# The experts sublayer of a six-sublayer decoder: gate logits started in the attention's last steps, first-layer products ahead of the gates, bias and output by batch

## The chip, the cores and the metric

The kernel runs on one core of one Trainium2 chip. The metric is the device time in microseconds of one execution, as the median of several runs; a smaller time is better.

## What is computed

Eight batch elements of 256 tokens with 128 channels pass through six sublayers, each followed by a layer norm. The change touches the end of the fifth (a cross attention) and the sixth, a mixture of eight experts of which each token uses two:

```python
def _L1_ffn_ref(x, Wg, bg, W1, b1, W2, b2, gamma, beta):
    logits = jnp.einsum('bsd,de->bse', x, Wg) + bg
    topk_vals, topk_idx = jax.lax.top_k(logits, TOP_K)          # TOP_K = 2 of 8 experts
    topk_w = jax.nn.softmax(topk_vals, axis=-1)
    h = jax.nn.relu(jnp.einsum('bsd,edf->bsef', x, W1) + b1)    # 128 -> 256
    eo = jnp.einsum('bsef,efd->bsed', h, W2) + b2               # 256 -> 128
    sel = jnp.take_along_axis(eo, topk_idx[..., None], axis=2)
    mixed = jnp.sum(sel * topk_w[..., None], axis=2)
    y = mixed + x
    ...
    return gamma * (y - mu) * jax.lax.rsqrt(var + LN_EPS) + beta
...
x = _layernorm(x + _L1_xattn_ref(x, ctx_1024, ctx_1024, ...), axis=-1)
x = _layernorm(x + _L1_ffn_ref(x, ...), axis=-1)
```

## The kernel before

Each engine runs its own program, one sublayer after the other; semaphores are the only order between engines. `X` holds the tokens as 16 tiles of 128 tokens (two tiles, `NT`, to a batch element), `xT` the same turned, so that channels lie on partitions. `env.ps` is PSUM, eight banks of 512 words.

**The attention's end** (class `CrossAttention`). PE's loop over 64 steps ends with two `value_half`, and then for the last element: `turn_mixed` (line 2067, 4 transposes), `turn_context` (line 2074, 2 transposes) and `project_out` (line 2080, 2 products of two instructions each). Between them ACT copies (`copy_mixed` line 2150, `copy_context` line 2157) and DVE divides (2209, 2211), adds (2222) and takes moments (131, 136). POOL finishes the norm: `root_pool` (148, 150) and `apply` (156), which writes `X` and raises `x_done[4]` by one for each element.

**The experts, up to the gates** (class `Experts`). `Turned.pe` (line 581) turns each element of `X` by two transposes as its `x_done` comes, through banks 0 and 1, and ACT copies it to `xT` (line 588). When all eight are there PE makes the logits of 16 tiles (line 2294, 32 instructions). DVE then runs the gates as one chain (2371 to 2392): top two by MAX8 and FIND_INDEX8, one-hot masks, and a softmax of two by ACT's exponential (2344). PE turns the gates tile by tile (2299), ACT copies them (2347), PE multiplies them by `b2` (2303), and DVE adds `X` (2396): that starts the accumulators `acc`.

**The experts' products.** For each element and expert, `hidden` (line 2315) is W1's product in two halves, into bank 0 or 1; ACT applies bias and relu (2357); `result` (line 2325) is W2's product into one of four banks; DVE adds it to `acc`, scaled by the token's gate (2427). PE runs `hidden` two experts ahead of `result`. `elements` writes the first two and the last two elements out and puts the four in between into a loop of two; ACT and POOL use the loop of `pairs`. Behind experts 1, 3 and 5 of the next element DVE does one of the three steps of `finish`: moments; apply, gamma, beta, the residual (156, 2410, 2412, 2414) and moments again; the last norm, which raises `x_done[5]`. POOL takes the roots.

**The end.** SP waits for all eight `x_done[5]` and stores all of `X` with one DMA (line 2498). The weights of the experts (`w6`, one DMA at line 2495) are loaded during the attention, just ahead of the maxima that its first step needs.

## Time and profile before

| | us |
|---|---|
| median of 3 runs | 748.71 |
| lowest and highest | 748.63 and 752.01 |
| the profiled execution | 750.57 |
| its span in the trace | 748.8 |

Engine busy shares over the span are 80% for PE, 54% for DVE, 37% for ACT and 29% for POOL; the mean granted clock of TensorE is 0.843 of full speed. In all rows times are microseconds from the start of the span, `L12` is line 12 of the kernel, and a clock of 1.00 is 2.4 GHz and 0.50 is 1.2 GHz. PE is the engine's products, PEld its weight loads, which overlap them. A product of 32-bit numbers is two instructions in the trace, a transpose is one.

### The profile page before, as it was taken

The page shows a single profiled execution, that of the slowest core. Times are in us where ns is not written, and L with a number is a line of the kernel's source. Part 1 is how long each engine was busy: PE and PEld are TensorE (multiplying, and loading weights), DVE is VectorE, ACT ScalarE, POOL GpSimd, SP SyncE. Part 2 cuts the span into 40 slices and gives each one's busy share as a digit, 9 for nine tenths or more (in the row PEclk, how much of TensorE's full clock was granted, in tenths as well). Part 3 has the DMA queues.
Part 4 walks back from the last instruction along what each step waited for, and adds up shares of the span by engine and source line. Part 5 has one row for each costly group of instructions (what it writes and reads, how often), then busy time and mean ns, then how long its engine had stood idle before and what let it go on. Part 6 is the DMA issues. An engine that isn't in the chain of part 4 may idle for free. (4 is left out here: it accounts for less than half of the span.)

```text
span 748.8 us, 14961 instructions
## 1 busy us (share of the span) xinstructions
PE 598.0 (80%) x5824; PEld 432.0 (58%) x5824; DVE 406.7 (54%) x1084; ACT 276.5 (37%) x598; POOL 219.6 (29%) x376
## 2 busy tenths in 40 slices
PE   5899997729985288958999495388998859999993
PEld 5687876415553156626887381133333548999992
DVE  2457667161877025553556466678883133556555
ACT  0332222231442223333444143166777413444441
POOL 1022332512353546462344251012234200011111
PEclk9999999575976579967999586599899757999997
DMA  9100000100000200001012505724300000000001
GB/s 323 44 1 1 0 1 1 33 0 22 3 3 2 71 0 0 1 22 44 3 46 84 88 1 147 231 45 72 62 4 3 1 1 0 1 1 1 0 1 56
DMA packets 25711, 26.57 MB, mean 35 GB/s; under 512 B 1584, under 2 KB 23344, under 8 KB 25008
## 3 DMA queue, kind: packets, MB, share of 16 engines
q1 hardware_dynamic: 25648, 25.69, 12.7%
q8 instruction: 44, 0.72, 0.4%
q14 instruction: 19, 0.16, 0.1%
HBM read 17.89 MB, written 7.54 MB: 34 GB/s over the span
## 5 line engine op out<-in xcount | busy, mean ns | idle before, releaser
L2202 DVE TENSOR_REDUCE arena<-ps 128x4 f32<-128x1024 f32 x64 | 76.7, 1220 | 19.5 <-PE ps L2018 18.9
L2357 ACT ACTIVATE arena<-ps,arena 128x256 f32<-128x256 f32 x128 | 53.7, 470 | 66.1 <-PE ps L2315 66.1
L2142 ACT ACTIVATE arena<-ps 128x1024 f32<-128x1024 f32 x64 | 64.7, 1023 | 33.2 <-PE ps L2040 32.2
L2325 PEld LDWEIGHTS ps<-arena 128*128 128x128 f32 x512 | 67.1, 192 | 3.3
L148 POOL TENSOR_TENSOR arena<-arena,w 128x2 f32<-128x2 f32 x48 | 9.4, 196 | 202.5 <-DVE arena L136 202.3
L2315 PE MATMUL ps<-xT,arena 128*128 128x256 f32 (+1 forms) x256 | 68.2, 392 | 0.0
L2325 PE MATMUL ps<-arena 128*128 128x128 f32 x512 | 67.2, 275 | 0.0
L2427 DVE SCALAR_TENSOR_TENSOR arena<-ps,arena 128x128 f32<-128x128 f32 (+1 forms) x128 | 39.1, 345 | 46.4 <-PE ps L2325 44.8
L317 PE MATMUL ps<-xT,arena 128*128 128x256 f32 (+3 forms) x256 | 61.0, 399 | 1.1 <-ACT arena L412 1.1
L317 PEld LDWEIGHTS ps<-xT,arena 128*128 128x128 f32 x256 | 50.9, 202 | 8.5 <-ACT arena L412 1.5
L2315 PEld LDWEIGHTS ps<-xT,arena 128*128 128x128 f32 x256 | 45.6, 198 | 4.3 <-issue 0.2
L156 POOL TENSOR_SCALAR X<-arena 128x128 f32<-128x128 f32 x48 | 37.7, 794 | 28.8 <-ACT arena L143 27.2
L2057 PE MATMUL ps<-arena 128*32 128x256 f32 x512 | 42.7, 408 | 0.3 <-ACT arena L2142 0.3
L2040 PE MATMUL ps<-arena 51*128 51x256 bf16 x256 | 26.9, 291 | 15.9 <-DMA arena<-arena 15.3
L2018 PE MATMUL ps<-arena 48*128 48x256 bf16 x256 | 29.5, 319 | 10.6 <-DVE arena L2202 6.7
L150 POOL TENSOR_TENSOR arena<-arena,w 128x2 f32<-128x2 f32 x48 | 33.5, 697 | 3.9 <-POOL arena L148 0.2
L412 ACT ACTIVATE arena<-ps,arena 128x256 f32<-128x256 f32 x32 | 15.0, 473 | 41.8 <-PE ps L317 41.8
L2040 PEld LDWEIGHTS ps<-arena 51*128 51x128 bf16 x256 | 7.6, 96 | 39.4 <-DMA arena<-arena 17.2
L581 PE MATMUL ps<-w,X 128*128 128x128 f32 x80 | 19.0, 374 | 13.8 <-ACT xT L588 8.6
L131 DVE BATCH_NORM_STATS2 arena<-arena 128x6 f32<-128x128 f32 (+1 forms) x112 | 27.1, 284 | 4.4 <-POOL arena L728 2.2
L1209 ACT ACTIVATE arena<-ps,arena 128x256 f32<-128x256 f32 x32 | 12.5, 474 | 45.7 <-PE ps L1176 45.7
L1218 DVE TENSOR_TENSOR arena<-arena,ps 128x512 f32<-128x512 f32 x8 | 5.5, 687 | 40.2 <-PE ps L1169 40.2
(305 smaller groups left out, 1198.0 us busy)
## 6 DMA issues: line engine op xcount, KB each, us to landing
arena<-a_stacks SPq DMA_DIRECT2D x32, 192.0 KB, 4.6
a_stacks<-arena SPq DMA_DIRECT2D x8, 384.0 KB, 2.8
arena<-in_w SPq DMA_DIRECT2D x1, 2260.0 KB, 10.3
a_stacks<-arena SPq DMA_DIRECT2D x8, 256.0 KB, 2.9
arena<-in_w SPq DMA_DIRECT2D x1, 1221.0 KB, 7.2
xT<-in_xT SPq DMA_DIRECT2D x1, 1024.0 KB, 6.8
arena<-in_taps SPq DMA_DIRECT2D x1, 1024.0 KB, 8.8
ctxT<-in_ctxT SPq DMA_DIRECT2D x1, 1024.0 KB, 13.4
```

The lines of the kernel that those rows point to most:

```text
L150: pool.tensor_tensor(self.rstd[:, p, :], self.lnv[:, p, :], self.env.w0("minus_half"), ALU.pow).then_inc(self.rooted, 1)
L156: ins = dve.tensor_scalar(out(k), y[:, k, :], self.mv[:, p, k, 0:1], self.rstd[:, p, k:k + 1], ALU.subtract, ALU.mult)
L317: ins = pe.matmul(out[:, late:], self.taps[:, tap, j * P:(j + 1) * P], env.xT[:, b * T:(b + 1) * T - late], start=(late == 0), stop=(tap = ...
L2018: ins = pe.matmul(PS[:, k + i, c * T:(c + 1) * T], self.QS[self.place(i), slot, r, c * P:(c + 1) * P], self.KS[self.place(i), slot, r, :], ...
L2040: ins = pe.matmul(PS[:, k + i, c * T:(c + 1) * T], self.KS[rows(i), slot, r, c * P:(c + 1) * P], self.QS[rows(i), slot, r, :], start=True, ...
L2057: ins = pe.matmul(PS[A_COLS * m:A_COLS * (m + 1), misc(b), f * T:(f + 1) * T], self.V[:, b % PAIR, c, A_QUAD * f + m, A_COLS * j:A_COLS * ...
L2142: act.activation(self.E[:, Q % 2, 2 * (r % 2):2 * (r % 2) + 2, :, :], PS[:, k:k + 2, :].rearrange("p i (c t) -> p i c t", c=NT), ACT.Exp, ...
L2202: dve.tensor_reduce(mx[:, :, :, r], PS[:, k:k + 2, :].rearrange("p i (c k) -> p i c k", c=NT), AX.X, ALU.max).then_inc(self.mx_done, 1)
L2315: ins = pe.matmul(PS[:, e % 2, j * T:(j + 1) * T], w("W1")[:, c:c + P], x, start=True, stop=True)
L2325: ins = pe.matmul(PS[:, 2 + e % E_BANKS, k * P:(k + 1) * P], self.h[:, e % 4, j, k * P:(k + 1) * P], w("W2")[:, c:c + P], start=(j == 0), ...
L2357: ins = act.activation(self.h[:, n % 4, j, :], PS[:, n % 2, j * T:(j + 1) * T], ACT.Relu, bias=w("b1")[:, c:c + 1])
L2427: ins = dve.scalar_tensor_tensor(out=acc[:, k, :], in0=PS[:, 2 + e % E_BANKS, k * P:(k + 1) * P], scalar=gate[:, k, e:e + 1], in1=acc[:, k ...
```

## The change

In PE's program the turns and the logits of elements 0 to 4 and the turn of element 5 are put among the last steps of the attention, in a fixed order; ACT's copies likewise. The logits of element 5 open the experts. `hidden` and `result` products start then; the turns and logits of elements 6 and 7 come behind results 1 to 3. The gates are computed in two parts: 12 tiles first, and 4 tiles behind mix 3; ACT's exponentials stand behind relu 2 and relu 6. All gates of 16 tiles and 8 experts, 128 columns, are turned by one transpose behind result 8, and copied by one ACT instruction. `b2` is laid out anew, as 128 rows by four blocks of 128 columns with zeros between, so that a product of 32 rows picks one tile's eight experts; this `base` product is made once for each element, behind expert 1 of the next one, into bank 6 or 7. The first expert of an element starts from `X` itself in place of `acc`. `finish` adds the base, and forms gamma, root, beta and residual by four SCALAR_TENSOR_TENSOR, with `X + beta` made by POOL beforehand. The loops are written out. SP stores each element as its `x_done[5]` comes.

```diff
@@ -2105,9 +2105,21 @@
                     project_out(b - 1)
         value_half(A_PAIRS - 2)
         value_half(A_PAIRS - 1)
+        self.next.turn(pe, 0)
+        self.next.turn(pe, 1)
         turn_mixed(B - 1)
+        pe.wait_ge(self.y_done, B - 1)
+        self.next.logits(pe, 0)
+        self.next.turn(pe, 2)
+        self.next.logits(pe, 1)
         turn_context(B - 1)
+        self.next.turn(pe, 3)
+        self.next.logits(pe, 2)
         project_out(B - 1)
+        self.next.turn(pe, 4)
+        self.next.logits(pe, 3)
+        self.next.turn(pe, 5)
+        self.next.logits(pe, 4)
@@ -2174,7 +2186,13 @@
             if r == 5 and b:
                 copy_context(b - 1)
         copy_mixed(B - 1)
+        self.next.turned_copy(act, 0)
+        self.next.turned_copy(act, 1)
+        self.next.turned_copy(act, 2)
         copy_context(B - 1)
+        self.next.turned_copy(act, 3)
+        self.next.turned_copy(act, 4)
+        self.next.turned_copy(act, 5)
@@ -2245,9 +2263,14 @@
 E_EXP, E_HID = 8, 256
 E_BANKS = 4
 E_HALVES = E_HID // P
+E_FIRST = 6
+E_ROWS = 32
 class Experts(Sublayer):
+    R_BANK, LG_BANK, T_BANK, BASE_BANK = 2, 6, 7, 6
+    G_STEPS = 11
...
+    def turn_bank(self, b):
+        return b % PAIR if b < E_FIRST else self.T_BANK
+    def turn(self, pe, b):
+        env = self.env
+        pe.wait_ge(env.x_done[self.index - 1], b + 1 if b < E_FIRST else B)
+        if b >= PAIR:
+            pe.wait_ge(self.turned.ready, self.turned.base + b - 1)
+        if b == B - 1:
+            pe.wait_ge(self.turned.ready, self.turned.base + b)
+        for k in range(NT):
+            ins = pe.transpose(env.ps[:, self.turn_bank(b), k * P:(k + 1) * P], env.X[:, b * NT + k, :], env.ident)
+        ins.then_inc(self.turned.up, 1)
+    def turned_copy(self, act, b):
+        env = self.env
+        act.wait_ge(self.turned.up, self.turned.base + b + 1)
+        act.activation(env.xT[:, b * T:(b + 1) * T], env.ps[:, self.turn_bank(b), 0:T], ACT.Copy).then_inc(self.turned.ready, 1)
+    def logits(self, pe, b):
+        env = self.env
+        if b == 0:
+            pe.wait_ge(env.w_in[self.index + 1], 16)
+        if b >= E_FIRST:
+            pe.wait_ge(self.g_step, 1)
+        pe.wait_ge(self.turned.ready, self.turned.base + b + 1)
+        for t in range(b * NT, (b + 1) * NT):
+            ins = pe.matmul(env.ps[:, self.LG_BANK, t * E_EXP:(t + 1) * E_EXP], env.xT[:, t * P:(t + 1) * P], self.w("Wg"),
+                            start=True, stop=True)
+        ins.then_inc(self.lg_up, 1)
...
+        def bias(b):
+            if b >= PAIR:
+                pool.wait_ge(self.z_done, 3 * (b - 1))
+            pool.tensor_tensor(self.xb[:, b % PAIR, :, :], env.X[:, NT * b:NT * (b + 1), :],
+                               w("beta").unsqueeze(1).broadcast_to([P, NT, P]), ALU.add).then_inc(self.xb_done, 1)
+        bias(0)
+        bias(1)
+        for b in range(B):
+            self.inner.root_pool(pool, b, b % PAIR)
+            self.tail.root_pool(pool, b, b % PAIR)
+            if b + PAIR < B:
+                bias(b + PAIR)
...
+        def hidden(n):
+            b, e = divmod(n, E_EXP)
+            if n >= 2:
+                pe.wait_ge(self.h_act, n - 1)
             for j in range(E_HALVES):
                 c = (e * E_HALVES + j) * P
...
+                ins = pe.matmul(PS[:, n % 2, j * T:(j + 1) * T], w("W1")[:, c:c + P], env.xT[:, b * T:(b + 1) * T],
+                                start=True, stop=True)
             ins.then_inc(self.h_up, 1)
...
+        def result(n):
+            e = n % E_EXP
+            pe.wait_ge(self.h_act, n + 1)
+            if n >= E_BANKS:
+                pe.wait_ge(self.mixed, n - E_BANKS + 1)
             for k in range(NT):
                 for j in range(E_HALVES):
                     c = (e * E_HALVES + j) * P
...
+                    ins = pe.matmul(PS[:, self.R_BANK + n % E_BANKS, k * P:(k + 1) * P], self.h[:, n % 4, j, k * P:(k + 1) * P],
                                     w("W2")[:, c:c + P], start=(j == 0), stop=(j == E_HALVES - 1))
             ins.then_inc(self.o_up, 1)
...
+        def turn_gates():
+            pe.wait_ge(self.turned.ready, self.turned.all)
+            pe.wait_ge(self.g_step, 2 * self.G_STEPS)
+            pe.transpose(PS[:, self.T_BANK, 0:P], self.gate[:, :, :].rearrange("p t e -> p (t e)"), env.ident).then_inc(self.g_turned, 1)
+        def base(b):
+            rows = slice(E_ROWS * (b // 2), E_ROWS * (b // 2 + 1))
+            if b == 0:
+                pe.wait_ge(self.g_rows, 1)
+            if b >= PAIR:
+                pe.wait_ge(self.z_done, 3 * (b - PAIR) + 1)
+            for k in range(NT):
+                m = (b * NT + k) % 4
+                ins = pe.matmul(PS[:, self.BASE_BANK + b % PAIR, k * P:(k + 1) * P], self.gT[rows, :],
+                                w("b2")[rows, m * P:(m + 1) * P], start=True, stop=True)
+            ins.then_inc(self.base_up, 1)
+        self.logits(pe, E_FIRST - 1)
+        hidden(0)
+        hidden(1)
+        for n in range(B * E_EXP):
+            b, e = divmod(n, E_EXP)
+            if n + 2 < B * E_EXP:
+                hidden(n + 2)
+            result(n)
+            if n == 1:
+                self.turn(pe, E_FIRST)
+            if n == 2:
+                self.logits(pe, E_FIRST)
+                self.turn(pe, B - 1)
+            if n == 3:
+                self.logits(pe, B - 1)
+            if n == E_EXP:
+                turn_gates()
+            if e == 1 and b:
+                base(b - 1)
+            if n == B * E_EXP - 3:
+                base(B - 1)
...
+        def relu(n):
+            e = n % E_EXP
+            act.wait_ge(self.h_up, n + 1)
+            if n >= 4:
+                act.wait_ge(self.o_up, n - 3)
+            for j in range(E_HALVES):
+                c = e * E_HALVES + j
+                ins = act.activation(self.h[:, n % 4, j, :], PS[:, n % 2, j * T:(j + 1) * T], ACT.Relu, bias=w("b1")[:, c:c + 1])
+            ins.then_inc(self.h_act, 1)
+        def exponential(n, tiles):
+            act.wait_ge(self.g_step, self.G_STEPS * n + 3)
+            act.activation(self.col[:, 1, tiles], self.col[:, 0, tiles], ACT.Exp).then_inc(self.g_exp, 1)
+        for n in range(B * E_EXP):
+            relu(n)
+            if n == 2:
+                exponential(0, slice(0, E_FIRST * NT))
+            if n == 3:
+                self.turned_copy(act, E_FIRST)
+            if n == 4:
+                self.turned_copy(act, B - 1)
+            if n == 6:
+                exponential(1, slice(E_FIRST * NT, TILES))
+            if n == E_EXP + 1:
+                act.wait_ge(self.g_turned, 1)
+                act.activation(self.gT[:, :], PS[:, self.T_BANK, 0:P], ACT.Copy).then_inc(self.g_rows, 1)
...
+        def gates(n, first, end):
+            def step(ins, k):
+                ins.then_inc(self.g_step, 1)
+                dve.wait_ge(self.g_step, self.G_STEPS * n + k)
+            N = end - first
+            at = slice(first, end)
+            bc = lambda a: a.unsqueeze(2).broadcast_to([P, N, E_EXP])
+            col = lambda i: self.col[:, i, at]
+            dve.wait_ge(self.lg_up, end // NT)
+            step(dve.tensor_tensor(self.lg[:, at, :], PS[:, self.LG_BANK, first * E_EXP:end * E_EXP].rearrange("p (t e) -> p t e", t=N),
+                                   w("bg").unsqueeze(1).broadcast_to([P, N, E_EXP]), ALU.add), 1)
...
+        def mix(n):
+            b, e = divmod(n, E_EXP)
+            dve.wait_ge(self.o_up, n + 1)
+            if e:
+                dve.wait_ge(self.mixed, n)
+            for t in range(b * NT, (b + 1) * NT):
+                k = t % NT
+                ins = dve.scalar_tensor_tensor(out=self.acc[:, t, :], in0=PS[:, self.R_BANK + n % E_BANKS, k * P:(k + 1) * P],
+                                               scalar=self.gate[:, t, e:e + 1], in1=self.acc[:, t, :] if e else env.X[:, t, :],
+                                               op0=ALU.mult, op1=ALU.add)
+            ins.then_inc(self.mixed, 1)
+        def finish(b, step):
...
+            acc = self.acc[:, b * NT:(b + 1) * NT, :]
             if step == 0:
...
+                dve.wait_ge(self.mixed, E_EXP * (b + 1))
+                dve.wait_ge(self.base_up, b + 1)
+                dve.tensor_tensor(acc, acc, PS[:, self.BASE_BANK + p, 0:T].rearrange("p (k c) -> p k c", k=NT),
+                                  ALU.add).then_inc(self.z_done, 1)
+                dve.wait_ge(self.z_done, 3 * b + 1)
+                self.inner.moments(dve, acc, b, p)
             elif step == 1:
...
+                dve.wait_ge(self.inner.rooted, 2 * b + 2)
+                dve.wait_ge(self.xb_done, b + 1)
+                for k in range(NT):
+                    ins = dve.scalar_tensor_tensor(out=z[:, k, :], in0=acc[:, k, :], scalar=self.inner.mv[:, p, k, 0:1], in1=w("gamma"),
+                                                   op0=ALU.subtract, op1=ALU.mult)
+                ins.then_inc(self.z_done, 1)
+                dve.wait_ge(self.z_done, 3 * b + 2)
+                for k in range(NT):
+                    ins = dve.scalar_tensor_tensor(out=z[:, k, :], in0=z[:, k, :], scalar=self.inner.rstd[:, p, k:k + 1],
+                                                   in1=self.xb[:, p, k, :], op0=ALU.mult, op1=ALU.add)
+                ins.then_inc(self.z_done, 1)
+                dve.wait_ge(self.z_done, 3 * b + 3)
                 self.tail.moments(dve, z, b, p)
             else:
                 self.tail.apply(dve, lambda k: env.x_tile(b * NT + k), z, b, p, env.x_done[self.index])
...
+        gates(0, 0, E_FIRST * NT)
+        for n in range(B * E_EXP):
+            b, e = divmod(n, E_EXP)
+            mix(n)
+            if n == 3:
+                gates(1, E_FIRST * NT, TILES)
+            if b and e in (1, 3, 5):
+                finish(b - 1, e // 2)
         for step in range(3):
...
+            finish(B - 1, step)
@@ -2494,9 +2595,11 @@
                         sp.wait_ge(env.x_done[n - 2], B)
                     sp.dma_start(buf, d[f"w{n + 1}"]).then_inc(env.w_in[n + 1], 16)
                 layer.sp(sp)
-            sp.wait_ge(env.x_done[layers[-1].index], B)
-            sp.dma_start(out.rearrange("(t p) c -> p t c", p=P), env.X[:, :, :]).then_inc(stored, 16)
-            sp.wait_ge(stored, 16)
+            for b in range(B):
+                sp.wait_ge(env.x_done[layers[-1].index], b + 1)
+                sp.dma_start(out.rearrange("(t p) c -> p t c", p=P)[:, NT * b:NT * (b + 1), :],
+                             env.X[:, NT * b:NT * (b + 1), :]).then_inc(stored, 16)
+            sp.wait_ge(stored, 16 * B)
@@ -2611,7 +2714,8 @@
     w6, l6 = pack([
         ("Wg", i["L1_ffn_Wg"]), ("bg", rows(i["L1_ffn_bg"])), ("W1", i["L1_ffn_W1"].transpose(1, 0, 2)),
         ("b1", cols(i["L1_ffn_b1"])), ("W2", i["L1_ffn_W2"].reshape(E_EXP * E_HALVES, P, P).transpose(1, 0, 2)),
-        ("b2", i["L1_ffn_b2"]), ("gamma", rows(i["L1_ffn_gamma"])), ("beta", rows(i["L1_ffn_beta"])),
+        ("b2", np.where(np.arange(P)[:, None, None] // E_EXP % 4 == np.arange(4)[None, :, None],
+                        np.tile(i["L1_ffn_b2"], (P // E_EXP, 1))[:, None, :], 0.0)), ("gamma", rows(i["L1_ffn_gamma"])), ("beta", rows(i["L1_ffn_beta"])),
         ("iota", rows(np.arange(E_EXP))),
     ])
     x, ctx = i["x"].reshape(B * T, P), i["ctx_1024"].reshape(B * T, P)
```

## Rows read from the trace of the kernel before

**Rows 1.** Stretches: us, then each engine's busy us (instructions), clock, DMA share, GB/s.

```profile
585.40:595.10 9.70, 6.66 (x29) 4.12 (x26) 2.18 (x9) 4.01 (x11) 5.42 (x9) 0.64 0.00 0
595.10:602.20 7.10, 7.00 (x32) 6.90 (x32) 0.00 (x0) 1.27 (x1) 0.00 (x0) 0.50 0.00 0
602.20:608.65 6.45, 0.00 (x0) 0.00 (x1) 5.99 (x59) 0.21 (x1) 0.00 (x0) 0.50 0.00 1
608.65:612.20 3.55, 3.54 (x16) 1.88 (x16) 0.00 (x0) 0.00 (x0) 0.00 (x0) 0.53 0.00 0
612.20:614.30 2.10, 0.01 (x1) 0.01 (x1) 0.00 (x0) 2.02 (x4) 0.00 (x0) 1.00 0.00 0
614.30:620.40 6.10, 6.10 (x32) 5.88 (x32) 0.00 (x0) 0.00 (x0) 0.00 (x0) 0.59 0.01 3
620.40:626.60 6.20, 6.20 (x22) 5.12 (x22) 2.48 (x4) 2.31 (x6) 0.00 (x0) 0.57 0.00 0
626.60:735.70 109.10, 109.08 (x750) 102.63 (x748) 63.14 (x231) 51.34 (x123) 12.39 (x28) 1.00 0.00 1
```

**Rows 2.** Timeline of PE, the experts' products: start, us, engine, line, operation, count.

```profile
620.41 5.44 PE L2315 MATMUL ps<-xT,arena 128*128 128x256 f32 x12
626.58 1.03 PE L2315 MATMUL ps<-xT,arena 128*128 128x256 f32 x4
...
731.98 1.03 PE L2315 MATMUL ps<-xT,arena 128*128 128x256 f32 x4
732.84 2.84 PE L2325 MATMUL ps<-arena 128*128 128x128 f32 x24
```

**Rows 3.** Timeline of all engines, the attention's last element; idle time in brackets.

```profile
584.34 1.07 PE L2057 MATMUL ps<-arena 128*32 128x256 f32 x16
585.48 0.60 ACT L2150 ACTIVATE arena<-ps 128x512 f32<-128x512 f32 x1 [1.19 <-PE ps L2057]
586.13 0.66 PE L2067 MATMUL ps<-w,arena 128*128 128x128 f32 x4 [0.72 <-ACT arena L2150]
587.70 0.44 PE L2074 MATMUL ps<-w,arena 128*128 128x128 f32 x2 [0.91 <-DVE arena L2211]
588.17 0.38 ACT L2157 ACTIVATE arena<-ps 128x256 f32<-128x256 f32 x1 [2.09 <-PE ps L2074]
588.61 1.23 PE L2080 MATMUL ps<-arena 128*128 128x128 f32 x4 [0.47 <-ACT arena L2157]
589.63 1.06 PE L581 MATMUL ps<-w,X 128*128 128x128 f32 x4
592.34 1.57 POOL L156 TENSOR_SCALAR X<-arena 128x128 f32<-128x128 f32 x2
```

**Rows 4.** Stretches as in rows 1, around changes of the clock.

```profile
346.00:350.00 4.00, 3.08 (x43) 2.32 (x43) 1.60 (x4) 1.98 (x7) 0.00 (x0) 0.90 0.00 0
574.00:575.00 1.00, 0.00 (x0) 0.00 (x0) 0.33 (x3) 0.00 (x0) 0.69 (x3) 1.00 0.03 7
588.00:589.00 1.00, 0.53 (x4) 0.39 (x3) 0.00 (x0) 0.38 (x1) 0.49 (x1) 0.56 0.00 0
```

**Rows 5.** Timeline of DVE, the tail behind PE's last product.

```profile
735.42 1.31 DVE L2427 SCALAR_TENSOR_TENSOR arena<-ps,arena 128x128 f32<-128x128 f32 x4
...
738.68 0.60 DVE L156 TENSOR_SCALAR arena<-arena 128x128 f32<-128x128 f32 x2 [1.07 <-POOL arena L150]
...
740.69 0.49 DVE L131 BATCH_NORM_STATS2 arena<-arena 128x6 f32<-128x128 f32 x2
```

**Rows 6.** DMA issues: operation, queue, count, KB each, median us to landing.

```profile
arena<-in_w SPq DMA_DIRECT2D x1, 2260.0 KB, 10.3
a_stacks<-arena SPq DMA_DIRECT2D x8, 128.0 KB, 2.6
out<-X SPq DMA_DIRECT2D x1, 1024.0 KB, 5.1
```

**Rows 7.** Timeline of PE where the attention's exponent products begin.

```profile
483.34 0.61 PE L2040 MATMUL ps<-arena 51*128 51x256 bf16 x4 [7.30 <-DMA arena<-arena]
```

More of the change, by code:

```diff
@@ L2324, in result @@
                     c = (e * E_HALVES + j) * P
-                    ins = pe.matmul(PS[:, 2 + e % E_BANKS, k * P:(k + 1) * P], self.h[:, e % 4, j, k * P:(k + 1) * P],
+                    ins = pe.matmul(PS[:, self.R_BANK + n % E_BANKS, k * P:(k + 1) * P], self.h[:, n % 4, j, k * P:(k + 1) * P],
                                     w("W2")[:, c:c + P], start=(j == 0), stop=(j == E_HALVES - 1))
             ins.then_inc(self.o_up, 1)
-        def element(b, p, first, last):
-            for e in range(E_EXP):
-                if not (last and e >= E_EXP - 2):
-                    hidden(b, e + 2)
-                result(b, e)
@@ L2335, in pe @@
-        hidden(0, 0)
-        hidden(0, 1)
-        elements(pe, element)
+        def turn_gates():
[13 more added lines that the diff above has]
+            ins.then_inc(self.base_up, 1)
```

135 lines of the change are left out of this document (26 added, 109 removed).

## The prediction

> **What bounds the kernel now.** I first read the stretches of the last sublayer, one row per stage, for busy time and granted clock [rows 1]. The reader is to see a chain in which one engine works while the others stand. From 585.4 to 595.1 the attention's last element drains through PE, ACT, DVE and POOL in turn, and X is turned. From 595.1 PE makes 16 tiles of gate logits (32 instructions, 7.00 us, clock 0.50). From 602.2 DVE computes gates for 5.99 of 6.45 us with PE at 0. From 608.65 PE turns the gates (3.54 us), ACT copies them, and from 614.3 PE makes the b2 products (6.10 us, 0.59). Only at 620.41 does the first hidden product start [rows 2]. From 626.6 to 735.7 PE is busy 109.08 of 109.10 us at 1.00, with DVE at 63.14 and ACT at 51.34: that stretch is PE's stream of products and nothing else. Then comes a tail of DVE and POOL steps, and one DMA that stores all of X.
>
> So there are three places where this change can act: the time before 620.41, the length of PE's stream, and the tail. Idle time of DVE, ACT or POOL inside the stream costs nothing.
>
> PE's step of one expert is (731.98 − 626.58) / 60 = 1.757 us, a hidden and a result product; PE ends at 732.84 + 2.84 = 735.68 [rows 2]. From the first hidden product at 620.41 to the fourth at 626.58 are 6.17 us; three hidden and one result product are two steps, 3.51 us, at full clock, so the half clock costs 2.66 us there. The rise lies at 625.7: a mean of 0.57 over 6.20 us is full clock for the last 0.14 of it [rows 1], some 5.3 us into the hidden products.
>
> **The change part by part. First: what stands ahead of hidden product 0.** PE's order after the last value products (end 584.34 + 1.07 = 585.41 [rows 3]) becomes: turns 0 and 1, turn_mixed, logits 0, turn 2, logits 1, turn_context, turn 3, logits 2, project_out, turn 4, logits 3, turn 5, logits 4, logits 5, hidden 0. Only 6 of 8 elements, no gates, no gate turns and no b2 products stand ahead.
>
> Prices: turn_mixed is 4 transposes in 0.66 us at full clock, so a turn (2) is 0.33; 4 turns' transposes at half clock take 1.06, a turn 0.53 [rows 3]. Logits of an element are 4 instructions: 4 × 7.00/32 = 0.875 at half clock [rows 1]. At full clock no row shows them; between half of that, 0.44, and 0.875 I take 0.47, four of the 24 result products that take 2.84 us [rows 2], nearest in kind (same weights, full clock).
>
> Turns 0 and 1 (0.66 us) fit between 585.41 and 586.13, where turn_mixed waited for the copy that ACT runs from 585.48 for 0.60 [rows 3]: free. If the cover failed they would cost 0.66. Behind turn_mixed's end at 586.79: logits 0 to 587.26, turn 2 to 587.59, logits 1 to 588.06. turn_context started at 587.70, so it waits 0.36 us behind the new work. ACT's copies of turns 0, 1 and 2 run in the gaps in which ACT waited (586.1 to 588.17), so copy_context is not held by them.
>
> From here the clock decides. It fell at 588.1 (0.56 over 588 to 589) behind a stretch in which PE had little to do [rows 4]. I let it fall there again: turn_context to 588.59, turn 3 to 589.12, logits 2 to 590.0 (the copy of the context lies beside them), project_out 1.23 to 591.22 (it ended at 589.84 [rows 3], so 1.4 later), turn 4 to 591.75, logits 3 592.6, turn 5 593.2, logits 4 594.0, logits 5 and hidden 0 at 594.9. That is **620.4 − 594.9 = 25.5 us earlier**. The half-clock start of 2.66 us is paid as before, so it cancels.
>
> The delay of project_out moves POOL's last norm from 592.34 + 1.57 = 593.91 [rows 3] to 595.3. The wait on it is turn 6, behind result 1, at 594.9 + 6.17 + 1.76 = 602.8. It is met by then.
>
> **Second: do the gates come in time?** Results 0 to 3 need no gate (four banks); result 4 needs mix 0. DVE starts gates for 12 tiles at 594.9; the chain for 16 tiles was 6.45 us [rows 1], which I take as the upper bound for 12. ACT's exponential now queues behind relu 2 and can cost some 2 us (hidden 2 ends about 600.2 at half clock). So gates by 603.4, mix 0 by 604.1 (two instructions of 1.31/4 [rows 5]). PE reaches result 4 at 601.1 + 3.5 steps + 1.6 = 608.8: 4.7 us to spare. Part two (4 tiles) starts near 607.5; even at 6.45 us it ends at 614, mix 4 at 614.6, and result 8 that waits for it comes at 608.8 + 4 × 1.757 = 615.8. Both cost nothing, with 4.7 and 1.2 us or more of cover. relu, with ACT at 51.34 of 109.1, has room for two copies and two exponentials. PE waits in order: behind turn 6 and both logits stand the next products; ACT's copies that they need come one step ahead.
>
> **Third: PE's stream gets longer**, at 100% busy, so each addition counts in full: turns 6 and 7, 0.66; logits 6 and 7, 0.94; one turn of all gates, 0.2 (a quarter of 0.66, up to the 0.44 that two took alone at 587.70 [rows 3]); base products, 8 × 4 instructions. Those have 32 rows; b2's with 8 rows took 6.10/32 = 0.191 mostly at half clock [rows 1]. Between 0.095 and 0.191 each (3.1 to 6.1 in all) I take 0.118, the result product's [rows 2]: 3.8. Sum **+5.6**.
>
> **Fourth: DVE.** Its four large b2 adds leave the path with the wait ahead of them. An element's finish gains an add of 128x256 and swaps one TENSOR_SCALAR pair and three such operations for four SCALAR_TENSOR_TENSOR. In the tail, 740.69 − 738.68 = 2.01 us become 4 × 0.33 = 1.31, and (2.01 − 0.63)/3 = 0.46 is added for the base [rows 5]: **−0.24**. In the stream DVE stays near its 58% and is not the bound. POOL gets 8 adds beside 12.39 busy us of 109: free. The table load on ACT at 595 and the memset on POOL lay beside PE work: nothing.
>
> **Fifth: the store.** 1024 KB took 5.1 us to land; the last piece is now 128 KB, 2.6 us for that size [rows 6]. The first seven go out during the stream, from SP's queue, which by then has issued all that the attention needed. **−2.5** (bounds: 0 if the size did not count, −4.5 if it counted in full, 7/8 of 5.1).
>
> **Sixth: the weights grow** by 384 columns, 192 KB on 2260 KB. That load was issued just ahead of the attention's first maxima, and PE waited 7.30 us for that queue until 483.34 [rows 7]. At 2260 KB in 10.3 us [rows 6] it is 0.9 us if all of it shows, 0 if none; I take **+0.5**.
>
> Sum: −25.5 + 5.6 − 0.24 − 2.5 + 0.5 = **−22.1 us**. The profiled execution took 750.57 us with a span of 748.8, the median of the runs is 748.71; the offset is that of the execution, so the difference goes on the median: **726.6 us** (profiled span about 726.7).
>
> **The rivals.**
> *The clock holds or comes back early.* PE now has work in nearly every gap from 585.4 to 595. Then hidden 0 starts at about 591.9 (every half-clock price above replaced by its full one) and the 2.66 us are not paid: 3.0 + 2.66 less, **721 us**; half of it, 724. For: PE stood idle for all of 574 to 575 at clock 1.00 [rows 4], and 16 dense transposes alone, from 608.65, raised it: 0.53 over their stretch, 1.00 over the 2.10 us behind them [rows 1]. Against: from 346 to 350 PE was busy 3.08 of 4.00 us and the mean is 0.90, so it fell even so [rows 4], and 7 us of dense logits never raised it. The Trainium skill (TensorE: Matmul & The Clock Gate, Part 4) says that full clock does not engage for transposes; by that rule the turns would give this rival nothing and I would leave it 0.05, and the sum would stay at 726.6. The row of 608.65 disagrees with the rule, so the chance stays at 0.17.
>
> *A wait takes the place of the one removed:* result 4 or result 8 waits for gates. Every microsecond past 608.8 or 615.8 costs one; with both parts as long as the full chain and an exponential 3 us late this gives 728 to **730**. For: DVE's small operations are a serial chain; against: the cover computed above. 0.07.
>
> *The straight-line code is slower than the loops it replaces,* 0.05 us a step: 64 × 0.05 = 3.2, **730**. It would need 0.35 us a step to take the gain back. Against: PE's first two and last two elements are straight-line code already, and the last 24 products ran at 0.118 each [rows 2], where the stream's mean is 109.1/750 = 0.145 [rows 1]. 0.04.
>
> *Slower than before: the base products drop the clock in every element.* They use few rows; in the b2 products the clock fell (0.59 mean from 614.3, full for the first 1.1 us) and came back at 625.7, 10.3 us later [rows 1]. If each of eight base groups did that, 5.1 us are lost per element, 41 in all: 726.6 + 41 = **768**. It turns into a loss from 22.1/8 = 2.8 us per element. Against: a base group is 0.5 us between steps of dense products. 0.04.
>
> **How the numbers follow.** Forecast 0.68 (its own range 724 to 730: start of hidden 0 ±1.5, base −0.7 to +2.3, store ±1, weights −0.5 to +0.4, the point at which the clock rises ±1). With the clock rival below and the two mild ones above, 720 to 731 leaves out some 0.15. This kernel's measurement tells about 0.5% (3.7 us) from no change. Faster 0.95, within 0.01, slower 0.04.
>
> **What would show it.** First hidden product near 595 in the profile of after, with half clock in its first few us; PE without gaps from there for about 121.5 us (115.3 + 5.6 + small), at 1.00 behind the rise; no wait of PE on DVE at results 4 and 8; the last store landing within 3 us of its issue. A start before 593 at full clock shows the clock rival; clock below 1.00 in the stream, the slow one; a step over 1.8 us, the code.

## The result, and the profile after

The changed kernel takes **724.47 us** (720.60 to 727.88, 4 runs) where the kernel before, run beside it, takes 750.36 (748.63 to 753.39): a ratio of 0.965 (0.959 to 0.971). The forecast was 726.6. Medians here are of all runs of a kernel, while ratios leave out runs over 1.5% above its fastest, which matters most for e_late_turns: three of its six runs remain, with a median of 726.22, and its trace is of one that is left out. The profiled execution took 723.72 us with a span of 721.5; before it was 750.57 and 748.8, so 27.3 us of span are to be explained.

Stretches of the kernel after; the columns are those of [rows 1]:

```profile
585.50:591.30 5.80, 5.58 (x51) 5.15 (x47) 2.21 (x10) 2.96 (x8) 2.84 (x6) 1.00 0.00 0
591.30:597.00 5.70, 5.55 (x34) 4.79 (x34) 4.96 (x47) 3.22 (x9) 3.53 (x5) 1.00 0.00 1
597.00:603.00 6.00, 6.00 (x45) 5.69 (x44) 3.16 (x16) 2.73 (x8) 0.00 (x0) 1.00 0.01 3
603.00:712.40 109.40, 109.40 (x740) 101.43 (x738) 62.49 (x240) 48.74 (x118) 16.68 (x34) 1.00 0.03 10
712.40:719.30 6.90, 0.02 (x1) 0.00 (x0) 4.33 (x17) 0.00 (x0) 1.77 (x4) 0.64 0.00 0
719.30:721.50 2.20, 0.00 (x0) 0.00 (x0) 0.00 (x0) 0.00 (x0) 0.00 (x0) 0.50 0.21 60
```

Read the clock first. In [rows 1] it is 0.50 to 0.59 nearly everywhere between the attention and 625.7; here it is 1.00 from 585.5 to 712.4. Then PE's column: busy 5.58 of 5.80 us where before it had 6.66 of 9.70, and no stretch at 0. The six stretches of [rows 1] ahead of the first hidden product have become one of 5.80 us.

Timeline of PE from the attention's last value products to the first results (start, us, engine, line, operation, count; idle time would stand in brackets), after; the lines are 2316 turn, 2332 logits, 2067, 2074 and 2080 the attention's own, 2363 hidden, 2375 result:

```profile
584.48 1.07 PE L2057 MATMUL ps<-arena 128*32 128x256 f32 x16
585.48 0.66 PE L2316 MATMUL ps<-w,X 128*128 128x128 f32 x4
586.27 0.66 PE L2067 MATMUL ps<-w,arena 128*128 128x128 f32 x4
586.76 0.51 PE L2332 MATMUL ps<-arena,xT 128*128 128x8 f32 x4
587.12 0.42 PE L2316 MATMUL ps<-w,X 128*128 128x128 f32 x2
587.38 0.51 PE L2332 MATMUL ps<-arena,xT 128*128 128x8 f32 x4
587.83 0.44 PE L2074 MATMUL ps<-w,arena 128*128 128x128 f32 x2
...
588.74 0.71 PE L2080 MATMUL ps<-arena 128*128 128x128 f32 x4
...
590.15 1.29 PE L2332 MATMUL ps<-arena,xT 128*128 128x8 f32 x8
591.29 3.25 PE L2363 MATMUL ps<-xT,arena 128*128 128x256 f32 x12
594.38 1.05 PE L2375 MATMUL ps<-arena 128*128 128x128 f32 x8
595.27 1.03 PE L2363 MATMUL ps<-xT,arena 128*128 128x256 f32 x4
```

Against [rows 3] the bracketed gaps are filled. `turn_context` starts 2.28 us behind the end of the value products, as before (2.29), `project_out` takes 0.71 in place of 1.23 because the clock did not fall, and the first three hidden products take 3.25 us where [rows 2] shows 5.44.

Waits of PE and its weight loads from 585 to 721, after (engine, line, releaser: us in total, times, longest):

```profile
PEld ps L2363 <- ACT arena L2428: 0.5, 1, 0.5
PEld ps L2316 <- issue: 0.4, 1, 0.4
PEld ps L2067 <- ACT arena L2162: 0.4, 1, 0.4
PEld ps L2332 <- issue: 0.2, 1, 0.2
```

No row names DVE: PE never waits for gates or mixes. The one wait inside the stream is `hidden(2)`, for the first relu.

Timeline of PE around one base group (line 2392), and of all engines from the last base group to the end, after:

```profile
700.03 1.03 PE L2363 MATMUL ps<-xT,arena 128*128 128x256 f32 x4
...
701.88 0.71 PE L2392 MATMUL ps<-arena 32*128 32x128 f32 x4
...
702.51 1.13 PE L2363 MATMUL ps<-xT,arena 128*128 128x256 f32 x4
...
704.37 1.03 PE L2363 MATMUL ps<-xT,arena 128*128 128x256 f32 x4
...
709.73 0.71 PE L2392 MATMUL ps<-arena 32*128 32x128 f32 x4
...
710.37 2.05 PE L2375 MATMUL ps<-arena 128*128 128x128 f32 x16
...
712.46 0.61 DVE L2493 SCALAR_TENSOR_TENSOR arena<-ps,arena 128x128 f32<-128x128 f32 x2 [0.29 <-PE ps L2375]
713.10 0.42 DVE L2505 TENSOR_TENSOR arena<-arena,ps 128x256 f32<-128x256 f32 x1
...
718.69 0.60 DVE L156 TENSOR_SCALAR X<-arena 128x128 f32<-128x128 f32 x2 [1.08 <-POOL arena L150]
```

DMA issues, after (operation, queue, count, KB each, median us to landing), beside [rows 6]:

```profile
arena<-in_w SPq DMA_DIRECT2D x1, 2452.0 KB, 10.6
out<-X SPq DMA_DIRECT2D x8, 128.0 KB, 1.8
```

The last of those eight stores is issued at 719.32, so the end lies 2.2 us behind it.

**The account of the traces.** Each row is a difference of starts or ends in the two timelines.

| term | predicted | measured |
|---|---|---|
| end of the value products to hidden 0: 620.41 − 585.41 = 35.00, now 591.29 − 585.55 = 5.74 | −25.5 | −29.3 |
| half-clock start of the stream (2.66 before) | 0 | −2.7 |
| turns and logits 6 and 7, gate turn | +1.8 | +1.4 |
| base products | +3.8 | +6.6 |
| `hidden(2)` waits for relu | 0 | +0.5 |
| PE's end to the last store's issue: 7.55, now 6.90 | −0.24 | −0.65 |
| last store's issue to the end: 5.5, now 2.2 | −2.5 | −3.3 |
| weights: issue to the first exponent product, 11.81, now 11.95 | +0.5 | +0.14 |
| sum | −22.1 | −27.3 |

The base row is 8 × 0.83: the step with a base group lasts 702.51 − 700.03 = 2.48 us and the next 704.37 − 702.51 = 1.86 where a plain one lasts 1.757, so (2.48 − 1.757) + (1.86 − 1.757) = 0.83. The sum meets the 27.3 us of the spans.

### The profile page after: what moved, and what is told of

The parts are those of the page before. It is cut to its first block and busy times, and to the rows that moved or that the text cites. A ratio compares the mean times of both kernels' runs of the same rounds, so it can differ in the third digit from the quotient of the medians.

```text
span 721.5 us, 14657 instructions
## 1 busy us (share of the span) xinstructions
PE 585.3 (81%) x5809; PEld 421.1 (58%) x5809; DVE 405.5 (56%) x1091; ACT 273.4 (38%) x595; POOL 225.8 (31%) x383
## 5 line engine op out<-in xcount | busy, mean ns | idle before, releaser
L2363 PE MATMUL ps<-xT,arena 128*128 128x256 f32 x256 | 66.7, 384 | 0.1
L2493 DVE SCALAR_TENSOR_TENSOR arena<-ps,arena 128x128 f32<-128x128 f32 x112 | 33.9, 344 | 38.6 <-PE ps L2375 38.3
L131 DVE BATCH_NORM_STATS2 arena<-arena 128x6 f32<-128x128 f32 x112 | 27.2, 284 | 4.3 <-POOL arena L728 2.2
L581 PE MATMUL ps<-w,X 128*128 128x128 f32 x64 | 14.5, 359 | 13.3 <-ACT xT L588 8.4
## 6 DMA issues: line engine op xcount, KB each, us to landing
arena<-in_w SPq DMA_DIRECT2D x1, 2452.0 KB, 10.6
```

Source lines behind the costliest of these rows:

```text
L131: ins = dve.bn_stats(self.stats[:, p, k, :], y[:, k, :])
L2363: ins = pe.matmul(PS[:, n % 2, j * T:(j + 1) * T], w("W1")[:, c:c + P], env.xT[:, b * T:(b + 1) * T], start=True, stop=True)
L2493: ins = dve.scalar_tensor_tensor(out=self.acc[:, t, :], in0=PS[:, self.R_BANK + n % E_BANKS, k * P:(k + 1) * P], scalar=self.gate[:, t, e: ...
```

## The experiments

**What they have to tell apart.** Theory A says that PE's work in the gaps of the attention's end is what kept the clock up, and that this, not only the moved work, carries the gain. Its rival is that the clock would have held anyway, or that it goes by something earlier in the execution. For the base group, theory C says that the dear thing is going from products of 128 rows to products of 32 and back; its rivals are the number of instructions or of weight loads. The rest measures single terms.

In this table v→h runs from the start of the last value product to hidden 0, h→r from there to the start of the last result product, r→s from there to the last store's issue, all in us of the trace. They leave out what lies ahead of 585: the place of the last value product alone varies from 579.8 to 586.5 us among traces of kernels that are the same up to there, and the medians carry that as well. So sizes of single terms are read from these distances, and the medians are the verdict on the whole.

| kernel | v→h | h→r | r→s | span | median |
|---|---|---|---|---|---|
| before | 35.4 | 115.0 | 7.8 | 748.8 | 750.36 |
| after | 6.1 | 120.9 | 7.2 | 721.5 | 724.47 |
| e_after | 6.1 | 120.9 | 7.2 | 718.2 | 721.34 |
| e_late_turns | 11.9 | 123.3 | 7.2 | 731.0 | 730.15 |
| e_one_store | 6.1 | 120.9 | 7.2 | 724.6 | 726.98 |
| e_no_base | 6.1 | 114.1 | 6.7 | 715.5 | 717.55 |
| e_gates_first | 11.8 | 123.3 | 7.2 | 730.5 | 731.41 |
| e_base_128rows | 6.1 | 117.8 | 7.2 | 714.3 | 716.54 (one run) |
| e_base_pair | 6.1 | 119.2 | 7.2 | 714.5 | 723.14 |
| e_best | 6.1 | 119.2 | 7.1 | 717.6 | 720.67 |
| e_after_b | 6.1 | 120.9 | 7.2 | 720.3 | 723.25 |
| e_turns_tail | 7.2 | 122.1 | 7.2 | 724.0 | 724.41 |
| e_rows_early | 6.1 | 117.7 | 6.8 | 715.3 | 718.40 |

The kernels from e_after to e_no_base ran on one chip, those from e_gates_first to e_best on another, the last three on a third; the kernel before had 750.19, 748.58 and 748.53 there.

### e_after and e_after_b: the changed kernel again

> The changed kernel itself, as the base of this series and for more executions of its clock. Theory A (the work now filling PE's gaps in the attention's tail keeps the clock at 1.00, and the first hidden product starts near 591.3): in this execution too the clock reads 1.00 from PE's last value product to the first hidden product, and that distance is again 5.8 us (591.29 - 585.55 + little). Theory B (the clock there is a matter of the moment at which a stretch of the execution falls): in some of the traces of this series with the same tail it reads 0.50 there, the distance is then near 9.5 us as forecast, and the time 3 to 6 us more.

> The changed kernel beside the two below on one chip. The distances inside the trace should repeat: 6.1 us from the last value product to the first hidden product, 120.8 from there to the last result product, 7.2 from there to the last store's issue; the clock 1.00 between the first two.

721.34 (ratio 0.964, 0.960 to 0.968) and 723.25 (0.968, 0.964 to 0.972). With the first measurement that is three sets of runs within 3.2 us, and three traces in which v→h is 6.1 us and the clock 1.00 behind the value products. The six kernels below that leave this stretch as it is (e_one_store, e_no_base, e_base_128rows, e_base_pair, e_best, e_rows_early) show the same 6.1 and 1.00. So in nine traces, on at least three chips, theory B's half clock does not appear once.

### e_late_turns: the turns and logits behind the attention

```diff
-        self.next.turn(pe, 0)
-        self.next.turn(pe, 1)
         turn_mixed(B - 1)
-        pe.wait_ge(self.y_done, B - 1)
-        self.next.logits(pe, 0)
...
         turn_context(B - 1)
...
         project_out(B - 1)
+        pe.wait_ge(self.y_done, B - 1)
+        self.next.turn(pe, 0)
+        self.next.turn(pe, 1)
+        self.next.logits(pe, 0)
...
```

> Only the turns and logits of the first elements are put back behind project_out (and ACT's copies behind the copy of the context); the products still start ahead of the gates. Theory A: PE has the old idle gaps again, the clock falls to 0.50 near the attention's end, six turns (0.53 each) and six logits (0.875 each) follow at half clock, and the first hidden product starts 7 us later than in the changed kernel with 2.7 us of half clock behind it: +7 to +10 us. If the clock were not touched by this work: turns and logits at full clock in sequence, +3.6 us and no half clock in the first hidden products.

730.15 (719.19 to 733.19; ratio 0.967, 0.960 to 0.973), 8.8 over e_after by all runs; the three runs that the ratio counts have a median of 726.22, 4.9 over it. So the size is read from the trace. Its stretches, columns as above:

```profile
585.00:590.00 5.00, 2.93 (x30) 1.56 (x26) 1.94 (x7) 1.69 (x3) 2.49 (x4) 1.00 0.00 0
590.00:591.00 1.00, 0.97 (x6) 0.97 (x7) 0.09 (x1) 0.00 (x0) 0.00 (x0) 0.74 0.00 0
591.00:600.00 9.00, 8.86 (x40) 8.22 (x39) 2.40 (x19) 2.31 (x6) 3.87 (x6) 0.50 0.00 0
600.00:604.00 4.00, 4.00 (x11) 3.19 (x11) 2.35 (x28) 1.86 (x5) 0.00 (x0) 0.50 0.01 2
604.00:610.00 6.00, 6.00 (x44) 5.69 (x44) 3.08 (x12) 3.21 (x9) 0.00 (x0) 0.99 0.00 0
```

With the gaps empty again (2.93 busy of 5.00 us) the clock falls at about 590.5 (0.74 over 590 to 591) and stays at 0.50 until 604.1 (0.99 over 604 to 610). The order costs 5.7 us ahead of hidden 0 and 2.4 in the stream, 8.2 together before rounding; the latter is near my 2.66 us of half-clock start. That is within theory A's 7 to 10 us and more than twice the 3.6 that moved work at full clock would cost. Nor is it the moment at which the stretch falls. The clock's last rise ahead of it, from the means of e_late_turns and of e_best, in this order:

```profile
580.00:581.00 1.00, 1.00 (x12) 0.49 (x12) 0.00 (x0) 1.00 (x1) 0.00 (x0) 0.88 0.00 0
576.00:577.00 1.00, 1.00 (x12) 0.20 (x8) 0.00 (x0) 0.52 (x1) 0.00 (x0) 0.62 0.00 0
```

It rises at 580.24 here and at 576.76 in e_best, and the value products end at 586.84 and 583.35: 6.6 us behind the rise in both, and only e_late_turns falls. Theory A holds, with one trace of the empty gaps in the new kernel beside that of the kernel before. One of the six executions took 719.19 at a mean clock of 0.881, where the other five have 0.855 to 0.865; it has no trace, and whether the clock held there is open.

### e_turns_tail: the turns in the gaps, the logits behind project_out

```diff
         turn_mixed(B - 1)
         pe.wait_ge(self.y_done, B - 1)
-        self.next.logits(pe, 0)
         self.next.turn(pe, 2)
-        self.next.logits(pe, 1)
...
-        self.next.logits(pe, 4)
+        for b in range(5):
+            self.next.logits(pe, b)
```

> Of the work in the attention's tail the turns stay and the logits go behind project_out. Theory A1 (the turns are enough to keep the clock): the clock stays 1.00, six logits of 0.62 us follow one another, and the first hidden product starts about 8 us behind the last value product: +2 us against the changed kernel. Theory A2 (the logits' share of the gaps is needed too): the clock falls to 0.50 before the first hidden product, logits take 0.875 each, the distance is near 10 us and the first three hidden products take 2.5 us more: +6 us.

724.41 (720.18 to 726.27; ratio 0.967, 0.961 to 0.973), 1.2 over e_after_b, too little for the medians to tell. The trace tells more:

```profile
585.40:588.00 2.60, 1.78 (x19) 1.11 (x12) 1.27 (x6) 1.53 (x4) 1.74 (x4) 1.00 0.00 0
588.00:590.00 2.00, 1.75 (x15) 1.51 (x15) 0.40 (x1) 0.84 (x3) 0.73 (x1) 1.00 0.00 0
...
592.80:593.20 0.40, 0.40 (x4) 0.35 (x3) 0.36 (x4) 0.00 (x0) 0.40 (x2) 0.98 0.00 0
593.20:596.00 2.80, 2.80 (x8) 2.26 (x7) 2.73 (x36) 1.32 (x4) 1.82 (x3) 0.50 0.01 3
...
596.40:597.00 0.60, 0.60 (x4) 0.48 (x4) 0.42 (x2) 0.00 (x1) 0.00 (x0) 0.83 0.00 0
```

Neither A1 nor A2 came out as written. The clock falls here too, but at about 593.2, 0.7 us into the hidden products and though PE had had work without a gap since `project_out` at 588.85, and it is back some 3.4 us later. Against e_after_b this order loses 1.0 us ahead of hidden 0 (two short waits return, on DVE and ACT) and 1.3 in the stream. So turns alone go with less time at half clock, about 3.4 us against the 13.7 of e_late_turns, and in this trace they are not enough; with the logits between them the clock held. One trace of each order does not tell how far this would repeat.

### e_gates_first: hidden 0 waits for the gates

```diff
         self.logits(pe, E_FIRST - 1)
+        pe.wait_ge(self.g_step, self.G_STEPS)
         hidden(0)
```

ACT's first exponential is moved ahead of its first relu, or the two engines would wait for one another.

> Only the order of products and gates is put back: the first hidden product waits for the gates of the first 12 tiles (ACT's first exponential moves ahead of its first relu, so that the gates can end). Theory: DVE's chain for 12 tiles, some 5.0 us behind the last logits of the part, is bared: the first hidden product starts about 5.5 us later than in the changed kernel (11.6 us behind the attention's last value product instead of 6.1), the clock falls in that gap, and the first three hidden products take 2.5 us more: +8 us. If the gain had come from the shorter chain alone (12 tiles, one gate turn, no b2 products ahead) and not from the products running beside the gates, the time would stay within 2 us of the changed kernel's.

731.41 (725.06 to 732.69; ratio 0.978, 0.972 to 0.983). PE's timeline at the wait, and the stretch behind it:

```profile
597.80 5.49 PE L2363 MATMUL ps<-xT,arena 128*128 128x256 f32 x12 [5.50 <-DVE arena L2484]
```

```profile
600.00:604.00 4.00, 4.00 (x14) 3.28 (x14) 0.00 (x0) 2.27 (x6) 0.00 (x0) 0.55 0.00 0
```

The wait costs 5.7 us, the gates of 12 tiles, and the clock that falls over it 2.5 more. Hidden products ahead of the gates are thus worth 8.1 us, not 5.7. The 2.5 are the same half-clock start that e_late_turns pays; no run has both edits, so the two prices can't be added. The 12-tile chain itself is 5.45 us in the kernel after (591.57 to 597.02), inside the 6.45 that I used as its bound.

### e_no_base: without the b2 products

Turn and copy of the gates, the base products and DVE's add of them are taken out, so `b2` is left out of the output.

> Leaves out b2: no base products, no turn of the gates, no copy of them, no add of the base. Theory: each base group costs PE 0.83 us (a step of 2.48 and the next of 1.86 instead of two of 1.757), so the distance from the first hidden product to PE's end falls from 121.1 by 8 x 0.83 + 0.1 = 6.7 to 114.4 us, and DVE's tail by 0.46. By the price of the prediction (0.118 an instruction) it would fall by 3.8 + 0.2 = 4.0. In time: -7.2 against -4.5 us. A further sample of the clock in the same tail.

717.55 (714.17 to 718.46; ratio 0.956, 0.952 to 0.960), 3.8 under e_after by the medians and 6.8 by h→r; every step behind the first few is 1.757 us. The distance is the measure: 8 × 0.83 + 0.11 for the gate turn = 6.75. In this trace the last value product stands 4.5 us later than in e_after (586.36 against 581.85), ahead of everything that was edited; the medians hold that variation too, and show less.

### e_base_128rows: the same base groups over 128 rows

```diff
-                ins = pe.matmul(PS[...], self.gT[rows, :],
-                                w("b2")[rows, m * P:(m + 1) * P], start=True, stop=True)
+                ins = pe.matmul(PS[...], self.gT[:, :],
+                                w("b2")[:, m * P:(m + 1) * P], start=True, stop=True)
```

> The base products take all 128 rows of the turned gates in place of 32, so that the base sums four elements' gates; count, columns and waits are the same. Theory C (products of 32 rows between products of 128 rows cannot overlap their weight loads, which makes a group 0.83 us): the step with a base group falls from 2.48 and 1.86 to about 1.757 + 0.47 = 2.23 and 1.757. Theory D (the number of weight loads and columns sets it, not the rows): 2.48 and 1.86 stay.

The same eight groups of four instructions of 128 columns, and as many weight loads; only the rows differ. PE's timeline:

```profile
680.79 0.61 PE L2392 MATMUL ps<-arena 128*128 128x128 f32 x4
681.23 1.03 PE L2363 MATMUL ps<-xT,arena 128*128 128x256 f32 x4
682.10 1.05 PE L2375 MATMUL ps<-arena 128*128 128x128 f32 x8
682.99 1.03 PE L2363 MATMUL ps<-xT,arena 128*128 128x256 f32 x4
```

From the group's start to the next hidden product are 681.23 − 680.79 = 0.44 us and the step behind it is 1.76; after has 702.51 − 701.88 = 0.63, a hidden pair of 1.13 in place of 1.03, and a step of 1.86. So 0.44 us a group are the products, near my 4 × 0.118 = 0.47, and 0.39 come from the 32 rows: 8 × 0.39 = 3.1, and h→r is 3.1 shorter. Theory C holds as a price of the rows. What the engine does in that time the trace shows in part: in after the group's first weight load starts at 701.87 and its first product at 701.88, while a plain hidden product's load starts 0.11 us ahead of it (704.26 and 704.37). The Trainium skill (TensorEngine Tiling (Array Packing), Key Properties) says that changing the tiling mode drains TensorE. It gives no time; the 0.39 us in and out fit a drain, which the traces do not show as such.

### e_base_pair: one base product for two elements

```diff
-            for k in range(NT):
-                m = (b * NT + k) % 4
-                ins = pe.matmul(PS[...], self.gT[rows, :], w("b2")[rows, m * P:(m + 1) * P], ...)
+            pe.matmul(PS[:, self.BASE_BANK + q % 2, :], self.gT[rows, :], w("b2")[rows, :], ...)
```

> The base of two elements is one product of 512 columns instead of four of 128: same numbers, the same columns streamed, a quarter of the weight loads, four groups instead of eight. If the weight loads make the excess of a group (C or D alike), a group of 512 columns costs about 0.43 (columns, four times the 0.107 of a hidden product's quarter) + 0.3, so 4 x 0.75 = 3.0 instead of 6.6: the distance from the first hidden product to PE's end falls from 121.1 to 117.5 us. If the columns alone set it, 8 x 0.83 stays, 121.1.

723.14 (716.66 to 724.79; ratio 0.968, 0.963 to 0.973). h→r is 1.6 us shorter, not the 3.6 expected. My arithmetic was at fault: 512 columns are two instructions and as long as the eight of 128 that they replace.

```profile
607.18 1.12 PE L2390 MATMUL ps<-arena 32*128 32x512 f32 x2
608.23 1.13 PE L2363 MATMUL ps<-xT,arena 128*128 128x256 f32 x4
```

A group now costs 1.24 us. A hidden product of as many columns takes 0.87 (682.10 − 681.23 above), which leaves 0.37 for the rows, near the 0.39: four groups fewer, 4 × 0.39 = 1.6. This is a second reading of the same price, at two instructions a group in place of four, and so it speaks against the rivals, the number of instructions or of weight loads.

### e_best: the pairs, and the last base added earlier

```diff
+            if n == B * E_EXP - 3:
+                dve.wait_ge(self.mixed, n + 1)
+                add_base(B - 1)
```

> The base by pairs as above, and the base of the last element is added before its last two experts, where DVE has room, not behind PE's end. Expected: 3.6 us less PE stream as in the run with pairs, and the distance from PE's end to the last store's issue falls by one add, 0.46 us, from 6.90 to 6.45. About 4 us less than the changed kernel, 717 against 721 us.

720.67 (718.07 to 723.93; ratio 0.966, 0.960 to 0.970). h→r stays at 119.2 and r→s is 7.1 in place of 7.2: the add left the tail, but it and the apply of element 6 fell together and delayed DVE's last mixes by about as much: the last one ends 1.06 us behind PE's end, where after has 0.65.

### e_rows_early: 128 rows with the right values, the add earlier still

POOL makes, from plain `b2` and a mask, sixteen blocks in which only a tile's own eight rows are not zero; a base group is one product of 128 rows and 256 columns.

```diff
+        for t in range(TILES):
+            ins = pool.tensor_scalar(self.rb[:, t, :], w("b2"), w("own")[:, t:t + 1], None, ALU.mult)
...
+            pe.matmul(PS[:, self.BASE_BANK + b % PAIR, 0:T], self.gT[:, :],
+                      self.rb[:, b * NT:(b + 1) * NT, :].rearrange("p t c -> p (t c)"), ...)
...
+            if n == B * E_EXP - 4:
+                dve.wait_ge(self.mixed, n + 1)
+                add_base(B - 1)
```

> The base as one product of 128 rows and 256 columns per element; POOL lays b2 out beforehand, one tile's eight rows at a time and zeros elsewhere, while it has nothing else to do. The base of the last element is added behind its fifth expert. Theory C (the change between 128 and 32 rows costs 0.4 us a group, whatever the group holds): the step with a base group is 1.757 + 0.44 = 2.20 and the next 1.757, so the distance from the first hidden product to the last result product is 117.8 instead of 120.8, and from there to the last store's issue 6.7 instead of 7.2. Together -3.5 us against the changed kernel on the same chip. If POOL's sixteen extra operations (about 0.8 us each) slowed DVE's gates, the first base would come late and show as a wait of PE.

718.40 (712.59 to 723.62; ratio 0.959, 0.954 to 0.965), 4.85 under e_after_b of the same chip. PE's timeline at the first group, and POOL's at the blocks:

```profile
609.75 0.60 PE L2396 MATMUL ps<-arena 128*128 128x256 f32 x2
610.18 1.03 PE L2369 MATMUL ps<-xT,arena 128*128 128x256 f32 x4
```

```profile
592.18 9.43 POOL L2350 TENSOR_SCALAR arena<-arena 128x128 f32<-128x128 f32 x16
```

A group is 0.43 us and the next step plain; POOL's 9.43 us end at 601.6, ahead of the first group at 609.75, and PE waits for none of it. h→r is 3.2 us shorter and r→s 0.4: 3.6, of the 5.0 by which the spans differ; the rest lies ahead of the last value product (582.44 against 583.88). The intervals of the two ratios still touch, so the size stands on the distances. By these it is 3.6 us shorter than the changed kernel, and it leaves nothing out.

### e_one_store: one DMA at the end

```diff
-            for b in range(B):
-                sp.wait_ge(env.x_done[layers[-1].index], b + 1)
-                sp.dma_start(...[:, NT * b:NT * (b + 1), :], ...).then_inc(stored, 16)
+            sp.wait_ge(env.x_done[layers[-1].index], B)
+            sp.dma_start(out.rearrange("(t p) c -> p t c", p=P), env.X[:, :, :]).then_inc(stored, 16)
```

> Only the store is put back: one DMA of 1024 KB at the end. Forecast of the prediction: +2.5 us. From the two traces, last issue to the end of the span is 5.57 us before and 2.18 after: +3.4 us in the trace, if nothing else comes of the eight stores (a sequencer or X being read during the stream). If the seven early stores cost the stream anything, the distance from the first hidden product to PE's end gets shorter than 121.1 us here; I expect it unchanged within 0.2. The tail of the attention is that of the changed kernel, so its clock is a further sample for A against B.

726.98 (725.97 to 728.84; ratio 0.970, 0.966 to 0.974), 5.6 over e_after.

```profile
719.08 0.42 SPq L2599 DMA_DIRECT2D out<-X  x1
```

From that issue to the end, 724.6, are 5.5 us where the eight pieces leave 2.2: 3.3 by the trace, with the stream unchanged at 120.9. The medians show some 2 us more. In the traces the last value product already stands 3.1 us later than in e_after (584.93 against 581.85), ahead of everything that was edited, so the store need not be the cause of those.

## Why the prediction was right and wrong

The time lay in the range, and the kinds of gain were the right ones in the right places. But two large terms were wrong in opposite directions, the clock by −6.4 us and the base by +2.8, and the sum missed the span's 27.3 us by 5.2. That 726.6 lies only 2.1 us from 724.47 is partly luck: the kernel before took 750.36 beside the changed one, not the 748.71 that I started from, and from 750.36 the sum gives 728.3.

**The clock: the step that failed first.** "I let it fall there again" put the fall of 588.1 [rows 4] into the new order. It did not happen in any of the nine traces of the changed tail: hidden 0 starts at 591.29 at clock 1.00, so the rival of 0.17 came true, priced at 591.9 and 721. Its two parts measured −3.8 and −2.7, 6.4 in all, where I had 5.66; the rest is the logits, which advance 0.36 us an element at full clock and not 0.47, and turns at 0.22 to 0.26 and not 0.33. What misled me was the weighing: the row of 346 to 350 and the dense logits were put against the row of 608.65, in which 16 transposes at half clock were followed by 1.00. The last one was the nearest in kind. e_late_turns shows that my fall was right for an order with empty gaps; in the one trace of e_turns_tail turns alone only half serve.

The rule of the Trainium skill (TensorE: Matmul & The Clock Gate, Part 4) that transposes don't bring full clock is not borne out: PE had nothing but 16 transposes between 608.65 and 612.20 in the kernel before, at half clock, and the clock behind them was 1.00 [rows 1]. With turns as the only addition to the gaps, the clock spends about 3.4 us at half and not 13.7, which points the same way.

**The base: a term that was mis-sized.** "Between 0.095 and 0.191 each I take 0.118" gave 3.8 us with 6.1 as upper bound; it is 6.6, outside. The price of one instruction was right (0.44 us for four). What was missing was the change between 32 and 128 rows, 0.39 us a group. The b2 products of [rows 1] could not show it, since 32 of them stood in one block. A base group is 0.63 us "between steps of dense products", near the 0.5 that I wrote, and the clock stayed at 1.00 from 603.0 to 712.4, so the rival of 768 fell as argued.

**Gates come in time: right.** The cover was larger than computed: part one ends at 597.02, mix 0 at 597.66 and result 4 starts at 602.69, 5.0 us and not 4.7; mix 4 ends at 605.96 and result 8 starts at 609.72, 3.8 and not 1.2. (The rival's own case, an exponential 3 us late, makes 1.8 us of wait at result 8 and none at result 4, so 728; its 730 has no working.) "Result 4 or result 8 waits" didn't happen, by the table of waits. What I had not seen is the wait of `hidden(2)` for the first relu, 0.5 us once: only there two hidden products stand ahead with no result between. The kernel before has the same order and no such wait, since its first hidden products ran at half clock (5.44 us for three, [rows 2]) and the relu was done in time.

**Turns and logits in the gaps: right.** Turns 0 and 1 were free: `turn_mixed` starts 0.72 us behind the value products in both kernels. `turn_context` isn't late at all where I had 0.36, by the cheaper logits and turns.

**The tail.** −0.65 and not −0.24. The swap of DVE's operations goes as computed. In addition DVE's last mix ends 0.65 us behind PE's end (713.07 against 712.42), where before it was 1.05 (735.42 + 1.31 against 735.68), since it stood behind a backlog there [rows 5].

**The store.** −3.3 within the bounds of 0 and −4.5; 128 KB landed in 1.8 us and not the 2.6 of [rows 6], whose pieces of this size went elsewhere and at another time.

**The weights.** +0.14 of at most 0.9: the load took 10.6 us in place of 10.3, most of it ahead of the wait.

**The straight-line code** costs nothing: plain steps are 1.75 to 1.76 us, as before. My comparison of 0.118 with a mean of 0.145 showed nothing on this: the mean takes in the hidden products, of 256 columns, and the 0.118 only result products, of 128.

## What to carry to other kernels

Work put into the waits of a chain is worth more than its own time where it also keeps TensorE's clock up: moving the turns and logits back costs 8.2 us here, 2.4 of them in products that were not moved. Before costing an edit at the lower clock, ask what the edit itself does to the stretch ahead of the fall. And price a small product by the products it stands between: four instructions of 32 rows cost 0.83 us among products of 128 rows and four of 128 rows 0.44; e_rows_early, padded with zeros to 128 rows, pays 0.43 for the same values and is 3.6 us shorter by its trace.

## What was not expected of the hardware

- A group of 32-row products between 128-row ones costs 0.37 to 0.39 us beyond its own products, with two instructions in the group or with four.
- Turns and products of 8 columns in the gaps kept the clock at 1.00 over the attention's end; with the same work behind it the clock stood at 0.50 for 13.7 us, 590.5 to 604.1 in e_late_turns, though PE was busy 8.86 of the 9.00 us from 591 to 600.
- The clock can fall while PE works without a gap: at about 593.2 in e_turns_tail, among hidden products and with no gap since 588.85 (one trace).
- The eight stores of 128 KB landed in 1.8 us (median), where the one of 1024 KB took 5.1.
